# A fourth PSUM bank taking turns in the last groups of the mix, and VectorE's group loop written out

### Which function is being tuned?

```python
h = relu(layernorm(x))                      # x: 4096 x 128
d = adj.sum(axis=1) ** -0.5                 # adj: 4096 x 4096
x = x + ((d[:, None] * adj * d[None, :]) @ h) @ W.T
h = relu(layernorm(x))
node = h @ W1                               # 4096 x 16
hw = einsum('nc,kcf->nkf', h, W2)           # W2: 16 x 128 x 128
mixed = einsum('nk,nkf->nf', node, hw)      # "the mix"
x = x + relu(adj @ mixed + node @ b)
```

### What does the change do?

In groups 5 to 7 product q = 3 of the odd tiles goes to bank 5 instead of bank 3, all but the last tile of group 7; such products, and those that follow them, wait for the reading of two tiles ago. The first use of bank 5 waits until chunk 7 has been copied out, and the last stage's first chunk, whose sum is in bank 5 too, waits until the last of these products was read. VectorE's loop over groups 2 to 5 is replaced by four calls with constants; with it go the semaphore values from a register in its waits, in these groups and in groups 6 and 7. The work of each engine and its order stay as they are.

```diff
--- before.py
+++ after.py
@@ -83,6 +83,7 @@
     EPS = 1e-5
     NM = NC - 1
     LATE = (E + 2) * G
+    SPARE = 5
     assert F == P and NC == 8 and NU == 8 and G == UJ
 
     with ExitStack() as ctx:
@@ -183,8 +184,20 @@
         ps_y, ps_node = ps[6], ps[6]
         ps_t, ps_node_t = ps[7], ps[7]
 
-        def mix_bank(q, t):
+
+
+        def mix_bank(q, t, g=0):
+            if q == 3 and t % 2 and SPARE <= g and (g, t) != (NC - 1, G - 1):
+                return ps[5]
             return ps[4] if q == 2 and t % 2 else ps[q]
+
+        def bank_back(q, t, g):
+
+            if q == 2:
+                return 2
+            if q == 3 and SPARE <= g and (g, t) not in ((SPARE, 0), (NC - 1, G - 1)):
+                return 2
+            return 1
 
         def scalar_banks(t):
             return [0, 1]
@@ -950,7 +963,7 @@
                             dve.wait_ge(step.sem, step.base + (step.n - KQ + 2))
                         else:
                             dve.wait_ge(s_bank[q - 1], idx + 1)
-                        ins = nc.vector.scalar_tensor_tensor(out=acc, in0=mix_bank(q, t)[:, kk * F:(kk + 1) * F],
+                        ins = nc.vector.scalar_tensor_tensor(out=acc, in0=mix_bank(q, t, g)[:, kk * F:(kk + 1) * F],
                                                              scalar=node[:, par, t * K + k:t * K + k + 1],
                                                              in1=before, op0=ALU.mult, op1=ALU.add)
                         if kk < KQ - 1:
@@ -996,17 +1009,13 @@
             copy_node(0, 0)
             group(0, 0, v, first=True)
 
-            per = 2 * ((KQ - 1) * sum(Q - len(scalar_banks(t)) for t in range(G)) + PREP)
             group(1, 1, v)
-            base = v.n - per
-            with dve.Fori(1, NC // 2 - 1) as it:
-                step = Steps(s_v, it * per + base)
-                group(it * 2, 0, step)
-                group(it * 2 + 1, 1, step)
-                assert step.n == per, (step.n, per)
-            step = Steps(s_v, base + per * (NC // 2 - 1))
-            group(NC - 2, 0, step, more=1)
-            group(NC - 1, 1, step, more=0)
+            group(2, 0, v)
+            group(3, 1, v)
+            group(4, 0, v)
+            group(5, 1, v)
+            group(NC - 2, 0, v, more=1)
+            group(NC - 1, 1, v, more=0)
 
             def add_back(n, c, h):
                 dve.wait_ge(s_back, n + 1)
@@ -1117,11 +1126,13 @@
                         pe.wait_ge(s_w2_lo, Q)
                     if first and t == 1 and q == 2:
                         pe.wait_ge(s_evac, 3)
-                    back = 2 if q == 2 else 1
+                    back = bank_back(q, t, g)
                     if not (first and t < back):
                         pe.wait_ge(s_bank[q], g * G + (t + 1 - back))
+                    if q == 3 and (g, t) == (SPARE, 1):
+                        pe.wait_ge(s_pg, NC)
                     cols = slice(q * CH, (q + 1) * CH)
-                    three(mix_bank(q, t)[:, :], (tile(h2_hi[par][:, :], t), tile(h2_lo[par][:, :], t)),
+                    three(mix_bank(q, t, g)[:, :], (tile(h2_hi[par][:, :], t), tile(h2_lo[par][:, :], t)),
                           (w2_hi[:, cols], w2_lo[:, cols])).then_inc(s_prod, 1)
 
             def last_chunk(a, b_):
@@ -1171,6 +1182,7 @@
                 if more > 0:
                     nodes(g + 1, 1 - par, more > 1)
                 else:
+                    pe.wait_ge(s_bank[3], g * G + 2)
                     open_chunk(NM, 0)
                     unit_by_high(0, 0, 0, first=True)
                 mix_products(g, par, 3)
@@ -1240,8 +1252,6 @@
             back(NC - 1, 1)
 
 
-PREP = 4 + 4 + 5 + 5 + 2
-
 
 def kernel(x, adj, L0_gnn_W, L1_gnn_W1, L1_gnn_W2, L1_gnn_b):
     import numpy as np
```

### Where does the old version spend its time?

The page is one execution under the profiler, slowest core; times in us unless marked ns, Lnnn a source line. Parts: engine busy times, 40 slices in busy tenths (PEclk is TensorE's granted clock), DMA queues, the critical chain, the costliest instruction groups (busy, mean ns, idle before and its releaser), DMA issues.

```text
span 599.5 us, 6626 instructions
## 1 busy us (share of the span) xinstructions
PE 539.0 (90%) x1996; PEld 357.6 (60%) x1996; DVE 441.1 (74%) x775; ACT 300.9 (50%) x514; POOL 100.0 (17%) x115
## 2 busy tenths in 40 slices
PE   0955397898999999999999999898999999999997
PEld 0312243343444656677677777676787787787775
DVE  2555767959697775867668889779787877877875
ACT  3354120201104045745667768786666666666663
POOL 0000000000000000004456566788000000000000
PEclk9968598797999999999999999999999999999999
DMA  8999979999494995710000000008999999999931
GB/s 352 400 420 399 419 290 408 397 373 362 179 350 160 324 351 165 282 52 0 2 0 2 1 1 0 2 2 270 350 349 369 378 363 364 371 350 382 355 128 35
DMA packets 62044, 146.19 MB, mean 244 GB/s; under 512 B 2480, under 2 KB 8768, under 8 KB 59456
## 3 DMA queue, kind: packets, MB, share of 16 engines
q1 hardware_dynamic: 56944, 142.61, 64.2%
q10 hardware_dynamic: 5072, 3.23, 1.8%
HBM read 143.74 MB, written 2.10 MB: 243 GB/s over the span
## 4 chain that ended last, share of the span: by engine, by line
PE 73%; DVE 9%; DMA 8%; SPq 5%; ACT 3%; issue 2%; DVEq 0%; ACTq 0%
PE ps L1149 19%; PE ps L1079 18%; PE ps L1155 10%; PE ps L1055 5%; PE ps L1057 5%; PE ps L1056 5%; DMA slots<-adj_t 5%; SPq L389 4%; PE ps L1134 4%; DMA slots<-adj 3%; DVE accs L953 2%; PE ps L1191 2%; DVE adj_lo L963 2%; PE ps L1141 1%; PE ps L1050 1%
## 5 line engine op out<-in xcount | busy, mean ns | idle before, releaser
L963 DVE TENSOR_TENSOR adj_lo<-units,adj_hi 128x2048 fp32r<-128x2048 f32 x64 | 149.2, 2334 | 37.1 <-ACT adj_hi L649 37.1
L649 ACT ACTIVATE adj_hi<-units 128x2048 fp32r<-128x2048 f32 x64 | 122.8, 1921 | 61.9 <-PE ps L1155 61.9
L1079 PE MATMUL ps<-strips,feat 128*128 128x512 f32 x248 | 118.0, 625 | 23.5 <-ACT feat L529 23.4
L1079 PEld LDWEIGHTS ps<-strips,feat 128*128 128x128 f32 x248 | 50.0, 203 | 88.9 <-issue 77.9
L1149 PE MATMUL ps<-adj_hi,mixed_hi 128*128 128x512 f32 x256 | 101.4, 396 | 1.2 <-ACT adj_hi L649 1.2
L1149 PE MATMUL ps<-adj_hi,mixed_lo 128*128 128x512 f32 x256 | 99.9, 390 | 0.0
L481 POOL TENSOR_TENSOR accs<-accs,prods 128x512 f32<-128x512 f32 x32 | 45.4, 1418 | 312.4 <-DVE accs L953 312.0
L638 ACT ACTIVATE prods<-ps,node 128x128 f32<-128x128 f32 x256 | 69.8, 386 | 32.7 <-PE ps L1057 25.1
L1155 PE MATMUL ps<-adj_lo,mixed_hi 128*128 128x512 f32 x256 | 70.8, 398 | 1.4 <-DVE adj_lo L963 1.4
L805 DVE TENSOR_TENSOR part<-part,strips 128x3072 f32<-128x3072 f32 (+6 forms) x27 | 60.3, 2232 | 7.3 <-DMA strips<-adj_t 5.7
L1149 PEld LDWEIGHTS ps<-adj_hi,mixed_hi 128*128 128x128 f32 x256 | 48.1, 188 | 17.4 <-issue 6.1
(11 more groups left out here) (116 smaller groups left out, 634.4 us busy)
## 6 DMA issues: line engine op xcount, KB each, us to landing
units<-adj_t SPq DMA_DIRECT2D x64, 1024.0 KB, 6.6
slots<-adj_t SPq DMA_DIRECT2D x25, 1024.0 KB, 10.9
slots<-adj SPq DMA_DIRECT2D x5, 2048.0 KB, 17.8
strips<-adj_t SPq DMA_DIRECT2D x4, 1792.0 KB, 16.8
strips<-adj_t SPq DMA_DIRECT2D x4, 1536.0 KB, 16.0
strips<-adj_t SPq DMA_DIRECT2D x4, 1280.0 KB, 14.3
strips<-adj_t SPq DMA_DIRECT2D x4, 1024.0 KB, 8.7
strips<-adj_t SPq DMA_DIRECT2D x8, 512.0 KB, 4.4
```

Source lines behind the costliest of these rows:

```text
L649: nc.scalar.activation(adj_hi[u % 2][:, :], unit[u], ACT.Copy).then_inc(s_hi, 1)
L963: nc.vector.tensor_tensor(adj_lo[u % 2][:, :], unit[u], adj_hi[u % 2][:, :].bitcast(F32), ALU.subtract).then_inc(s_lo, 1)
L1079: ins = nc.tensor.matmul(total[c][:, :], feat[:, k, :], chunk_of(k, c), start=k == 0, stop=False)
```

### What were the times without the change?

| | |
|---|---|
| time, median of 3 runs | 599.57 us (598.7 to 602.54) |
| the profiled execution: own time, span | 601.24 us, 599.5 us |
| TensorE (PE) matmul busy | 539.0 us, 90% |
| VectorE (DVE) busy | 441.1 us, 74% |
| ScalarE (ACT) busy | 300.9 us, 50% |
| GpSimd (POOL) busy | 100.0 us, 17% |
| chain that ended last | PE 73%, DVE 9%, DMA 8%, SP queue 5%, ACT 3%, issue 2% |
| mean granted TensorE clock | 0.96 of full |

### Faster or slower?

The edit saved 0.62% of the run time.

The two kernels were run 22 times each, side by side. The changed kernel took 595.24 us in the median (593.26 to 598.81), the kernel before 599.35 us (596.71 to 602.54). The ratio is 0.9938, with a 95% interval of 0.992 to 0.9957, so the gain is 2.6 to 4.8 us, and 3.7 us is the middle. Applied to the 599.57 us of before it gives 595.9 us, where 597.2 us had been forecast.

The account below looks back on a forecast made before the run. The prediction took TensorE as full in the mix's first groups and waiting on VectorE's bank reads from group 5. Gains of 1.85 and 0.6 us, about 2.4 us off 599.6, gave 597.2 us, range 595.6 to 599.8.

Parts of the forecast that it names:

- The main cause of the gain: Group 6's first tile: its fourth product goes to the bank read one tile earlier, so TensorE's 2.46 us wait goes.
- not all of the wait would arrive: Group 6: only 1.05 us of VectorE idle time plus 0.8 us of slack can be gained, 1.85 us.
- the shorter waits: TensorE's waits beside the long one, about 1.1 us; half counted, 0.6 us, in group 7.
- 0.2 us to the loop: VectorE's loop written out saves register work, perhaps 0.2 us in group 5; the 2.4 us figure stayed.
- The forecast's argument that the first groups can gain nothing: Mix, 280 to 300 us: TensorE is busy 20.00 of 20 us, so bank or loop change gives nothing.
- The rival, that straight-line code stalls VectorE on fetches: VectorE's written-out code: fetch stalls of some tenths of a us per group eat the gain, 601 us.

Follow-up runs that it names:

- run 22: Not a label but a count: both kernels were run 22 times each, side by side; changed 595.24 us, before 599.35 us in the median.
- one-pass loops: The change's banks, with VectorE's groups 2 to 5 as two loops of one pass each, against the kernel before: ratio 0.9954 (0.9922 to 0.9986).

### Why the forecast had the right sign and too small a sum

**The main cause of the gain was forecast rightly.** At the end of group 5 VectorE is behind by a chain of small layernorm operations, and TensorE stood 2.46 us in group 6 before it could overwrite the fourth product's bank. With that product's tiles alternating between two banks the wait is gone, and the stretch from group 6's node reduction to the last tile's products takes 26.85 us instead of 29.00. With the alternation kept for only two tiles, the last of group 5 and the second of group 6, it takes 27.07 us and the kernel's time (the loop written out too) is 0.9946 of the one before (0.9914 to 0.9977). With only the first of the two, TensorE still waited 2.02 us, one tile later, its clock fell behind that wait, and no change of the time could be seen (0.9999, 0.997 to 1.0028).

Of the 3.03 us by which the mix is shorter in the profiles, 2.15 us lie there and 0.88 us in the groups of VectorE's loop. The banks without the written-out loop weren't measured, so 2.15 us is their share by place.

**That not all of the wait would arrive was right, and its size nearly so.** The forecast took 1.05 us of VectorE's idle time and 0.8 us of slack of TensorE behind the low part of the next group's features, 1.85 us for group 6. It was 2.11. From the node reduction, that low part starts 1.48 us earlier (9.45 instead of 10.93 us), because two more gaps of VectorE closed: 0.22 us ahead of group 5's last tile, by the loop, and 0.1 us within group 6's first; the gap of 1.05 us itself is 1.14 us between starts, since operations without a gap between them overlap a little. The slack was used up as said, and TensorE now waits 0.54 us for the low part. VectorE runs without a gap through most of group 6 and sets its pace.

**The step that failed is where the shorter waits are.** The forecast put 0.6 us of them into group 7 and gave 0.2 us to the loop. In the trace of the kernel before the three short waits lie in group 4 (0.61 us, behind the longest gap of VectorE's loop) and group 5 (0.28 and 0.20 us); group 7 had none and gained 0.04 us. A fifth wait, 0.26 us in group 3, lay ahead of the stretch that the forecast looked at. The loop was worth 0.88 us of the mix: with it written out alone the stretch from the reduction of group 0's node values to that of group 6's took 108.01 us instead of 108.91. The row that the forecast rested on gave the total of the four waits, and not their places. Together the mix became 3.03 us shorter where 2.4 was said; the time measured side by side fell by 3.7 us, and its interval of 2.6 to 4.8 us holds 3.03 us with the 0.2 us behind the mix. That a forecast of 2.4 us came this near is partly luck: 0.6 us was claimed where nothing was to be gained, and 0.88 us left out elsewhere.

**The forecast's argument that the first groups can gain nothing was wrong in part.** TensorE is full between 280 and 300 us, around group 1, and from there it was carried over to groups 3 and 4. There VectorE was already late enough for its gaps to reach TensorE: TensorE waited 0.26 us for a bank in group 3 and 0.61 us in group 4. Counted from the reduction of group 0's node values, VectorE started the last tile of group 1 no earlier than before, that of group 2 0.16 us earlier, that of group 3 0.66 us and that of group 4 0.83 us.

**The loop alone gave no gain that could be measured.** Written out alone, it made its own stretch 0.9 us shorter, while the time had a ratio of 1.0002 (0.997 to 1.0035). In the profiled execution TensorE's granted clock fell from 1.00 to 0.50 behind the 2.29 us wait, which cost 1.5 us. It wasn't so in all: the two fastest of the ten executions, at the highest mean clock (0.974), took 595.53 and 595.77 us, where the kernel before took 596.79 us at that clock. By the traces, removing the wait therefore removes a risk as well as 2.46 us of idle time. How often it struck the kernel before isn't known: in two profiles of it, never.

**The rival, that straight-line code stalls VectorE on fetches, is refuted here.** VectorE's idle time behind the layernorm chain became shorter in each of the loop's groups (0.31 us, against 0.40 to 0.75 in the loop), and with the loop written out alone the stretch that holds them was 0.9 us shorter. Why VectorE idled longer in the loop, for its register instructions or for another reason, stays open.

**What isn't the change's.** The profiled spans differ by 6.1 us, but 2.88 us of that lie ahead of the mix, in a stage that the change leaves alone; two profiles of the unchanged kernel differ there by 4.4 us. In the first of them TensorE's clock was at 0.66 on average between 135 and 145 us, in the second and in the changed kernel at 1.00.

### What carries over to other kernels?

Give a bank its second buffer for as long as its reader lags, and no shorter: moving one product only moved the wait to the next tile, and moving four more than the two needed brought at most 0.2 us. Read each wait at its own time before giving it to a cause, and look for what a loop adds on an engine that is nearly the limit: here it was 0.1 to 0.4 us of idle time per group. Compare stretches between the same instructions, not spans, when an untouched stage varies more than the effect.

### What did the runs show of the hardware?

- A wait of about 2 us can cost TensorE more than itself. In three kernels, after 1.96 to 2.29 us without work, the granted clock went to 0.50 for 3.4 us, once only 1.5 us after TensorE had restarted; in two profiles of another it stayed at 1.00 after 2.46 and 2.50 us. The Trainium skill, "TensorE: Matmul & The Clock Gate", Part 1, says that the monitor behind the gate runs freely and that the warm-up at the start of the same kernel varies with its phase. That an even longer wait was spared agrees with it, but no run here shows the phase to be the cause. The same kernel with and without the fall wasn't caught in traces; the mean clocks of the ten executions with the loop written out alone (0.957 with the fall, up to 0.974) suggest that it ran both ways.
- VectorE's TENSOR_TENSOR operations on 4 columns took 0.16 us alone and up to 1.20 us while GpSimd added, ending within 0.02 us of GpSimd's end. The accumulations that read one input from PSUM kept their 1.11 to 1.13 us for four, beside GpSimd's additions too. The Trainium skill, "SBUF — State Buffer", "Who interferes with whom", states that a VectorE instruction with two SBUF inputs contends with a GpSimd instruction that reads SBUF, and that the loser is blocked until the other is done; the trace agrees for the two TENSOR_TENSOR steps, of 1.07 and 1.20 us. The TENSOR_SCALAR step, with one input, was stretched too, to 0.60 us from the 0.17 us it took before the mix.
- A VectorE loop with register values in its waits showed 0.40 to 0.75 us of idle time behind the layernorm chain, the same values in two profiles, against 0.31 us with constants and 0.33 us in one-pass loops whose values had become constants.
